# A layer of causal attention and a quantised FFN on 8 cores: M kept in SBUF, transposes by DMA, the FFN kernel in column slabs

**Profile.** One profiled execution on the slowest core, in us unless ns is written; L12 is line 12 of the kernel. 1 busy time (PEld: TensorE's weight loads), 2 busy tenths in 40 slices (PEclk: granted clock), 3 DMA queues, 4 the chain that ended last, 5 costly groups with the idle time before them and its releaser, 6 DMA issues.

```text
span 1683.7 us, 20149 instructions; the slowest of 8 cores (1659.5 to 1683.7 us)
## 1 busy us (share of the span) xinstructions
PE 1477.5 (88%) x7585; PEld 710.6 (42%) x7585; DVE 745.9 (44%) x1167; ACT 360.7 (21%) x424; POOL 92.5 (5%) x157
## 2 busy tenths in 40 slices
PE   5779899988999997774995997999979999969997
PEld 1335455533444443332442443444434444434443
DVE  0036566685593485652861255013640122560036
ACT  0027577501111132222440200101000002100000
POOL 3000100000010000000000001000100000110001
PEclk9989899998999998886997999999979999969999
DMA  9986867898683488997549459854656854762524
GB/s 147 176 193 208 207 203 237 257 339 306 210 284 119 163 182 194 206 227 278 188 163 301 165 224 300 257 178 170 217 213 200 237 163 165 239 246 104 196 76 150
DMA packets 97886, 348.90 MB, mean 207 GB/s; under 512 B 8304, under 2 KB 49408, under 8 KB 72064
## 3 DMA queue, kind: packets, MB, share of 16 engines
q0 software_dynamic: 25760, 137.42, 30.6%
q1 hardware_dynamic: 49376, 168.25, 30.6%
q10 hardware_dynamic: 22656, 41.95, 6.9%
HBM read 288.88 MB, written 92.29 MB: 226 GB/s over the span
## 4 chain that ended last, share of the span: by engine, by line
PE 64%; DMA 23%; DVE 4%; issue 3%; ACT 3%; another core or an unknown queue 2%; POOL 0%; ACTq 0%; SPq 0%; DVEq 0%; POOLq 0%
PE pspool L662 15%; PE pspool L630 12%; PE pspool L681 10%; PE pspool L573 9%; PE pspool L548 8%; DMA mS<-pool 7%; PE pspool L601 7%; DMA xnTx<-pool 6%; DMA qpS<-pool 5%; PE pspool L533 2%; DMA out<-pool 2%; DMA pool<-nyS 1%; DMA pool<-wk 1%; PE pspool L643 1%
## 5 line engine op out<-in xcount | busy, mean ns | idle before, releaser
L548 PE MATMUL pspool<-pool 128*128 128x512 bf16 x1024 | 242.9, 396 | 35.5 <-DMA pool<-wk 18.4
L662 PE MATMUL pspool<-pool 128*128 128x512 bf16 (+3 forms) x1280 | 244.2, 355 | 14.8 <-DVE pool L998 11.1
L630 PE MATMUL pspool<-pool 128*128 128x512 bf16 x1024 | 225.5, 382 | 17.4 <-DMA pool<-xnTx 17.4
L573 PE MATMUL pspool<-pool 128*128 128x512 bf16 x1024 | 227.3, 385 | 13.4 <-ACT pool L695 13.4
L681 PE MATMUL pspool<-pool 128*128 128x512 bf16 x1024 | 223.1, 380 | 5.0 <-DVE pool L998 3.3
L601 PE MATMUL pspool<-pool 128*128 128x512 bf16 x1024 | 226.8, 383 | 0.0
L662 PEld LDWEIGHTS pspool<-pool 128*128 128x128 bf16 x1280 | 122.1, 100 | 137.4 <-issue 26.6
L548 PEld LDWEIGHTS pspool<-pool 128*128 128x128 bf16 x1024 | 101.3, 101 | 163.1 <-issue 59.9
L573 PEld LDWEIGHTS pspool<-pool 128*128 128x128 bf16 x1024 | 101.1, 99 | 137.6 <-issue 21.4
L630 PEld LDWEIGHTS pspool<-pool 128*128 128x128 bf16 x1024 | 100.6, 98 | 138.4 <-issue 21.5
L681 PEld LDWEIGHTS pspool<-pool 128*128 128x128 bf16 x1024 | 100.2, 98 | 126.9 <-issue 7.6
(11 more groups left out here) (84 smaller groups left out, 918.6 us busy)
## 6 DMA issues: line engine op xcount, KB each, us to landing
pool<-xo POOLq DMA_DIRECT2D x32, 1024.0 KB, 9.0
pool<-fker POOLq DMA_DIRECT2D x32, 1024.0 KB, 9.1
pool<-wvS SPq DMA_DIRECT2D x32, 1024.0 KB, 7.0
pool<-xnS SPq DMA_DIRECT2D x32, 1024.0 KB, 7.5
pool<-xnTo SPq DMA_DIRECT2D x20, 1024.0 KB, 9.6
pool<-xnTx SPq DMA_DIRECT2D x20, 1024.0 KB, 10.9
xnS<-pool ACTq DMA_DIRECT2D x32, 512.0 KB, 4.3
pool<-xx POOLq DMA_DIRECT2D x16, 1024.0 KB, 9.9
```

Of the source, the lines that this page charges most:

```text
L548: p = t.matmul(m.bank(b), u.wq[e][:, 128 * c:128 * c + 128], wk[:, 512 * c:512 * c + 512], start=c == 0, stop=c == NCH - 1)
L573: p = t.matmul(chunk3(m.bank(b), 256), u.slab[z % 3][:, 256 * c + 128 * h:256 * c + 128 * h + 128], rhs, start=c == 0, stop=c == NCH - 1)
L630: p = t.matmul(m.bank(bk), lhs, keys[:, c, :], start=c == 0, stop=c == NCH - 1)
L662: p = t.matmul(out, xn[:, 4 * (b - b0) + k, 128 * e:128 * e + 128], rhs, start=b == 0 and k == 0, stop=last and b == b0 + nb - 1 and k == 3)
```

**Timings so far.**

| quantity | before |
|---|---|
| time, median of 3 runs | 1694.03 us (1688.02 to 1846.49) |
| time of the profiled execution | 1685.27 us |
| its span, slowest core | 1683.7 us (the eight: 1659.5 to 1683.7) |
| TensorE matmul busy | 1477.5 us, 88% |
| VectorE busy | 745.9 us, 44% |
| ScalarE busy | 360.7 us, 21% |
| DMA, mean over the span | 207 GB/s |
| mean granted TensorE clock, slowest core | 0.938 |

**Task.**

```python
# x: (4, 4096, 2048) f32; Wk, Wq, Wv, ffn kernel: 2048 x 2048
xn = (x - mean(x)) / sqrt(var(x) + 1e-5)              # per row
K, Q, V = xn @ Wk.T, xn @ Wq.T, xn @ Wv.T
scores = Q @ K.T / sqrt(2048); causal mask; probs = softmax(scores)
attn = round(probs @ V * 1e4) / 1e4
# fake_quant(t, 8 bits, axis): clip(round(t / s), -127, 127) * s, s = max|t| / 127
ffn = fake_quant(relu(fake_quant(xn, -1) @ fake_quant(kernel, 0) + fake_quant(bias, -1)), -1)
out = x + attn + ffn
```

**Modification.**

- M is evicted straight into SBUF (16 tiles) and read from there; its trip through HBM is gone. The M stage uses eight banks, and its first eight jobs advance together, piece by piece, as the weights arrive.
- xn and the quantised xn (nx) are stored in HBM row by row, and DMAs with transpose=True on SyncE's queue bring them to SBUF transposed, 256 x 128 elements at a time; the transposes of line 533 are gone.
- The FFN kernel is read once, in eight slabs of 256 columns, and each slab has its maximum, its scales (through HBM) and its quantisation in turn. GpSimd adds the bias.
- Wv is cast on its way into the ring, which has four buffers and is filled from two queues.
- The E stages are gone: transposes of P stand between the matmuls of a D or H job (P_PLACES), and ScalarE copies them out.

```diff
-ORDER = [("D", 0), ("D", 1), ("E", 0), ("F", 0), ("E", 1), ("H", 0), ("F", 1), ("D", 2), ("H", 1),
-         ("E", 2), ("F", 2), ("D", 3), ("H", 2), ("E", 3), ("F", 3), ("H", 3)]
+ORDER = [("D", 0), ("D", 1), ("F", 0), ("H", 0), ("F", 1), ("D", 2), ("H", 1), ("F", 2), ("D", 3), ("H", 2),
+         ("F", 3), ("H", 3)]
+
+P_PLACES = {("D", 1): (0, range(4, 10), (8,)), ("H", 0): (1, range(1, 15), (8,)),
+            ("H", 1): (2, range(4, 15), (5, 11)), ("H", 2): (3, range(5, 15), (4, 9, 14))}
+
+PIECES = [(0, 1), (1, 1), (2, 2), (4, 2), (6, 2), (8, 2), (10, 2), (12, 2), (14, 2)]
+B_BANKS = (0, 1, 2, 3, 6, 7)
...
-    d.mS = nc.dram_tensor("mS", [8, 128, 16, 256], BF16, kind="Internal").ap()
-    d.xnS = nc.dram_tensor("xnS", [4, 128, 32, 512], BF16, kind="Internal").ap()
+    d.xnS = nc.dram_tensor("xnS", [S, E], BF16, kind="Internal").ap()
...
+def ring_load(q, d, u, item):
+
+    stage, G, part, z, loaded, _, released = item
+    dst = u.ring[z]
+    if released:
+        q.wait_ge(released[0], released[1])
+    if stage == "D":
+        d3 = chunk3(dst, 512)
+        q.dma_start(out=d3[:, :, 0:256], in_=d.xnTo[part]).then_inc(loaded, 16)
+        q.dma_start(out=d3[:, :, 256:512], in_=d.xnTx[part]).then_inc(loaded, 16)
+    elif stage == "F":
+        es, b, nb = part
+        for h in range(2):
+            rows = d.xnS[512 * b + 256 * nb * h:512 * b + 256 * nb * (h + 1), 512 * es:512 * es + 512]
+            q.dma_start(out=chunk3(dst[:, 1024 * nb * h:1024 * nb * (h + 1)], 512),
+                        in_=rows.rearrange("(k p) e -> p k e", p=128)).then_inc(loaded, 16)
+    else:
+        for h in range(2):
+            q.dma_start(out=chunk3(dst[:, 4096 * h:4096 * h + 4096], 512),
+                        in_=d.wv[part, :, 8 * h:8 * h + 8, :]).then_inc(loaded, 16)
+
+
...
+    def load_xnT(G):
+
+        for k in range(2):
+            q.wait_ge(s.xns[k], 16 * (2 * G + 2))
+        for b in (2 * G, 2 * G + 1):
+            for c in range(NCH):
+                q.dma_start(out=u.xnT[G % 2][:, 512 * c + 256 * (b % 2):512 * c + 256 * (b % 2) + 256],
+                            in_=d.xnS[512 * b:512 * b + 256, 128 * c:128 * c + 128],
+                            transpose=True).then_inc(s.xnT[G % 2], 16)
+
+    def store_xnT(G):
+        q.wait_ge(s.xnT[G % 2], 512 * (G // 2 + 1))
+        for b in (2 * G, 2 * G + 1):
+            q.dma_start(out=d.xnTo[b], in_=chunk3(u.xnT[G % 2], 512)[:, :, 256 * (b % 2):256 * (b % 2) + 256]
+                        ).then_inc(s.xto, 16)
+
+    def load_nx(k):
+
+        for c in range(NCH):
+            q.dma_start(out=u.nxl[k % 2][:, 256 * c:256 * c + 256],
+                        in_=d.nxS[256 * k:256 * k + 256, 128 * c:128 * c + 128],
+                        transpose=True).then_inc(s.nxl[k % 2], 16)
+
+    def load_other(k):
+
+        for z in range(2):
+            q.wait_ge(s.xns[z], 16 * (NT // 2 + k + 1))
+        if k:
+            q.wait_ge(s.xtx, 16 * k)
+        for c in range(NCH):
+            q.dma_start(out=u.xoT[:, 256 * c:256 * c + 256],
+                        in_=d.xnS[512 * k + 256:512 * k + 512, 128 * c:128 * c + 128],
+                        transpose=True).then_inc(s.xoT, 16)
 
...
+    q.wait_ge(s.pA, 48)
+    load_xnT(0)
+    store_xnT(0)
+    q.wait_ge(s.pA, 64)
+    load_xnT(1)
+    store_xnT(1)
+    for G in (2, 3):
+        q.wait_ge(s.pB, 16 * (G - 1))
+        q.wait_ge(s.xto, 32 * (G - 1))
+        load_xnT(G)
+        store_xnT(G)
...
+    for k in range(NT // 2):
+        if k + 2 < NT // 2:
+            q.wait_ge(s.pC, 8 * (k + 1))
+            load_nx(k + 2)
+        load_other(k)
+        if k == 5:
             q.wait_ge(s.xtx, 32)
-            load_item(0)
-            load_item(1)
...
+    def load_fk(z):
+        g.dma_start(out=chunk3(u.fk[z % 2], 256), in_=d.fker[z]).then_inc(s.fk[z % 2], 16)
+
+    g.wait_ge(s.anx, NT)
+    load_fk(0)
     for k in range(2):
         g.wait_ge(s.xns[k], 128)
-    g.dma_start(out=u.rcb, in_=d.rowS[1:2, :].partition_broadcast(128)).then_inc(s.rows, 16)
-    g.dma_start(out=u.scb, in_=d.rowS[0:1, :].partition_broadcast(128)).then_inc(s.rows, 16)
-    for c in range(3, 16):
-        g.wait_ge(s.dnk, c - 2)
-        g.dma_start(out=u.x[(32 + c) % 3], in_=d.fker[c]).then_inc(s.x[(32 + c) % 3], 16)
+        g.wait_ge(s.nxs[k], 128)
+    load_fk(1)
+    for z in range(8):
+        g.wait_ge(s.dsc, z + 1)
+        for t in range(2):
+            g.dma_start(out=d.rowS[t, z].rearrange("h p -> p h"), in_=u.scales[z % 2][:, 2 * t:2 * t + 2],
+                        allow_slow_non_contiguous=True).then_inc(s.rows, 16)
+        g.wait_ge(s.rows, 64 * z + 32)
+        for t, dst in ((0, u.scb[:, 256 * z:256 * z + 256]), (1, u.rcb[z % 2])):
+            g.dma_start(out=dst, in_=d.rowS[t, z:z + 1].rearrange("o h p -> o (h p)").partition_broadcast(128)
+                        ).then_inc(s.rows, 16)
+        if 1 <= z and z + 1 < 8:
+            g.wait_ge(s.ank, z)
+            load_fk(z + 1)
...
-    def transpose_tile(src, k):
-
-        for h in range(2):
-            bank_free(6 + h)
-            for c in range(8):
-                p = t.transpose(m.bankb(6 + h)[:, 128 * c:128 * c + 128],
-                                src[:, 1024 * h + 128 * c:1024 * h + 128 * c + 128], u.identb)
-            p.then_inc(s.ptr, 1)
-            copied[6 + h] = (s.atr, k + h + 1)
-
-
...
+    for z, (c0, n) in enumerate(PIECES):
+        t.wait_ge(s.wk0[z], 16)
+        t.wait_ge(s.wq0[z], 16)
+        for c in range(c0, c0 + n):
+            for e in range(8):
+                p = t.matmul(m.bank(e), u.wq0[:, 1024 * c + 128 * e:1024 * c + 128 * e + 128],
+                             u.wk[0][:, 512 * c:512 * c + 512], start=c == 0, stop=c == NCH - 1)
+                if c == NCH - 1:
+                    p.then_inc(s.pA, 1)
...
+    def transpose_p(G, i):
+        j, b = p_groups(G)[i]
+        k = p_groups_before(G) + i
+        if b == 0:
+            t.wait_ge(s.aexp, exps_until(G, j))
+        bank_free(6 + k % 2)
+        for c in range(2 if half_block(G, j, b) else 4):
+            p = t.transpose(m.bankb(6 + k % 2)[:, 128 * c:128 * c + 128],
+                            u.sb[:, home(G, b), j, 128 * c:128 * c + 128], u.identb)
+        p.then_inc(s.pE, 1)
+        copied[6 + k % 2] = (s.aE, k + 1)
+
...
+                    if c == NCH - 1:
+                        p.then_inc(s.pD, 1)
+                    if (i, c) in places:
+                        transpose_p(Ge, places[(i, c)])
...
+        a.wait_ge(s.pA, i + 1)
+        a.activation(u.m[i % 16][:, 512 * (i // 16):512 * (i // 16) + 512], m.bank(i % 8), AF.Copy).then_inc(s.aM, 1)
...
+        if i % 6 == 1 and 13 <= i <= 55:
+            z = (i - 13) // 6
+            a.wait_ge(s.dfk, z + 1)
+            a.activation(chunk3(u.nk, E)[:, :, 256 * z:256 * z + 256], chunk3(u.fk[z % 2], 256), AF.Copy,
+                         bias=-MAGIC).then_inc(s.ank, 1)
...
+    def slab_max(z):
+        if z == 0:
+            for h in range(2):
+                v.wait_ge(s.nxs[h], 128)
+        v.wait_ge(s.fk[z % 2], 16 * (z // 2 + 1))
+        v.tensor_reduce(u.scb[:, 256 * z:256 * z + 256], u.fk[z % 2].rearrange("p (c f) -> p f c", c=16), axis=AX.X,
+                        op=ALU.max, apply_absolute_value=True).then_inc(s.dmx, 1)
+
...
+    def slab_quant(z, k):
+        x = chunk3(u.fk[z % 2], 256)
+        v.wait_ge(s.rows, 64 * (z + 1))
+        v.tensor_tensor(x, x, u.rcb[z % 2].rearrange("p (o f) -> p o f", o=1).broadcast_to([128, 16, 256]),
+                        op=ALU.mult).then_inc(s.dch, 1)
+        v.wait_ge(s.dch, k + 1)
+        v.tensor_scalar(x, x, MAGIC, None, op0=ALU.add).then_inc(s.dfk, 1)
+        return k + 1
+
+    slab_max(0)
+    k = slab_scales(0, k)
+    for z in range(8):
+        if z + 1 < 8:
+            slab_max(z + 1)
+        k = slab_quant(z, k)
+        if z + 1 < 8:
+            k = slab_scales(z + 1, k)
```

More of the change, by code:

```diff
@@ L91, in buffers @@
     v.rsc = [m.const(4), m.const(4)]
-    v.wq = [m.bf16("Q", 4 * e, E) for e in range(16)]
+    v.wq0 = m.bf16("Q", 0, 16 * 1024)
+    v.wq = [m.bf16("Q", 32 + 4 * e, E) for e in range(8)]
     v.wk = [m.bf16("R", 16 * k, 4 * E) for k in range(2)]
+    v.m = [m.bf16("X", 4 * e, E) for e in range(16)]
     v.x = [m.f32("R", 32 + 8 * k, E) for k in range(3)]
     v.xnb = [m.bf16("R", 56 + 4 * k, E) for k in range(2)]
-    v.nxb = m.bf16("R", 64, E)
-    v.nxT = m.bf16("R", 68, E)
+    v.nxb = [m.bf16("R", 64 + 4 * k, E) for k in range(2)]
+    v.xnT = [m.bf16("R", 16 * k, 4 * E) for k in range(2)]
+    v.fk = [m.f32("R", 32 + 16 * k, 2 * E) for k in range(2)]
+    v.scb = m.f32("R", 64, E)
     v.stage = [m.bf16("R", 72 + k, 512) for k in range(3)]
[L100 to L111, removed]
+    v.nk = m.bf16("Q", 0, 16 * E)
+    v.bqb = m.f32("R", 32, E)
+    v.nxl = [m.bf16("R", 8 * k, 2 * E) for k in range(2)]
+    v.y = [m.f32("R", 40 + 8 * k, E) for k in range(2)]
+    v.nyb = [m.bf16("R", 56 + 4 * k, E) for k in range(2)]
```

(229 more changed lines are left out.)

420 lines of the change are left out of this document (152 added, 268 removed).

**Outcome.** The edit cost 17.4% of the run time.

The kernel became slower: 1984.4 us (median of 4 runs, 1979.6 to 1990.6), 1.174 times the kernel before (95% interval 1.166 to 1.182). Two of the four runs of the kernel before (1798.6 and 1846.5 us) fell into a slower state of the chip, and the ratio is taken without them. The profiled execution has a span of 1989.1 us against 1683.7.

The account below looks back on a forecast made before the run. With TensorE busy 88% of 1683.7 us, the kernel was taken as bound by matmuls plus gaps from its own bookkeeping. 1684 - 171 removed = 1513, plus 35 and 40 gives 1588, say 1585 us, range 1490 to 1700.

Parts of the forecast that it names:

- 5 slabs late by 7, +35: Q' stage: FFN kernel in eight slabs through two buffers, 28 us a slab against 21.3 us for six jobs, adding 35 us.
- The links that were listed: Q' stage, per slab: 2 MB load about 13 us, two VectorE passes over 4096 elements 9, rounding pass and cast about 6.
- +40: FFN stage: 224 transposing DMAs take 294 us against 227 us of matmuls; some may run past the stage, adding 40 us.
- 171 us: Removed: transposes of line 533 (56 us), waits for their copies (71), waits for copies of P's transposes (28), M-stage eviction waits (16).
- 28 were counted on: Transposes of P: 28 us of waits for VectorE's copies removed, since the transposes now stand inside other jobs.
- The strongest way to a slower kernel: FFN stage: a transposing DMA takes 2.2 us, the stage lasts 490 us instead of 227, total about 1813 us; slower: chance 0.15.

**Why the prediction was wrong.**

The prediction was 1585 us, 6% faster; measured were 1984 us, 17% slower.

**The cause.** The FFN kernel is quantised in eight slabs during the Q' stage, and the scales of each slab go to HBM as 512 pieces of 4 bytes before they are read back as rows. This store took 34 to 52 us for 2 KB in all, eight times, in a chain in which each slab waits for the one before. With the scales transposed on TensorE and stored as four rows of 512 bytes, and nothing else changed, the kernel took 1725.8 instead of 1984.4 us: 259 of the 290 us lost against 1694 are this store. The Q' stage, 243 us long in the kernel before, fell from 605 to 337 us, and TensorE's wait for the slab maximum from 305 to 82.5. With the scales in 128 pieces of 16 bytes instead, the kernel took 1705.5 us in one run.

**The step that failed.** The prediction said that a slab costs 28 us (load, maximum, scaling and cast in turn) against 21.3 us of matmuls, 5 slabs late by 7, +35. It listed the links of the chain and left out one, the way of the scales through HBM, though the diff shows it with a flag that calls it slow. A slab took 67 to 81 us, and the Q' stage grew by 362 us where 35 were forecast. The links that were listed came out near their prices once the store was mended: the load of 2 MB 11.8 us where 13 were expected (17.2 beside the 4-byte stores), scaling and rounding 6.7 and the cast 3.6 where about 11 were; only the maximum took 7.0 where 4.6 were. With rows of 512 bytes a slab still takes 35 to 41 us and the wait for it is 82.5 us, with pieces of 16 bytes it is 57.6: the term would have had to be +58 to +83, not +35. Part of the 82.5 is the experiment's own, since its transpose of the scales stands behind three jobs of matmuls.

**Its indirect costs.** While these stores run, other transfers are slow: a Q' store of 128 KB landed after a median of 17.4 us, and after 4.2 with the rows of 512 bytes; a store of transposed xn after 29.8 and 10.5. ScalarE waited 315 us in the Q' stage for its staging buffers, and 42 with the rows, and TensorE's wait for ScalarE behind it was 48.5 and 5.6 us. TensorE stood idle so long that its granted clock was on the mean 0.70 of 2.4 GHz in that stage (the lower level, 1.2 GHz, is 0.50), against 0.87 with the rows and 0.96 in the kernel before. That is no large cost in itself: the 1024 matmuls of Q' were busy for 244.2 us, against 239.4 with the rows and 227.3 in the kernel before. The Trainium skill says that a transfer needs 512 bytes for line rate and that below this the engines read, modify and write ("DMA: Bandwidth & Descriptors", Specifications). The traces agree in direction: 4.4 us for four rows of 512 bytes and 39.6 for 512 pieces of 4; that 128 pieces of 16 bytes took 7.3 us shows that the threshold is not all of it. No trace shows the reading and modifying itself.

**The transposing DMAs.** The prediction gave them 1.3 us each, so 294 us for the 224 of the FFN stage against 227 us of matmuls, and counted +40. The price was nearly right, by luck: it took 82 ns a packet from the stores of another queue, whose packets have 1.85 KB. The packets of the last 32 transposes took 21 ns each (8640 in 21.9% of 16 engines' 52 us), 0.36 us of the sixteen engines for each DMA; what takes the time is the queue that issues them, a median of 1.23 us for one and 1.47 on the mean over the 224. In the FFN stage sixteen of nx and sixteen of the other core's rows take 45 to 51 us, and eight jobs of matmuls take 28. The view of SyncE's queue over time (start, us):

```profile
947.65 25.21 SPq L429 DMA_TRANSPOSE pool<-nxS  x16
973.06 20.03 SPq L440 DMA_TRANSPOSE pool<-xnS  x16
```

TensorE waited 86 us for nx in that stage, and then 66 us for the second group's Q', whose load stands in the same queue behind the last 32. With plain DMAs of the same bytes, one for sixteen, the kernel took 1863.7 us in one run, 121 less; on top of the mended store the same edit took it from 1725.8 to 1598.0, 128 less. This term should have been +120 to +130: too little was counted for an overrun that the prediction itself put at 67 us, and nothing for what waits in the queue behind it. Of the 66 us, 40 stay even with plain DMAs; no term stood for them.

**What was removed.** The prediction took 171 us off, for 768 transposes, the waits for their copies, and waits for evictions. The transposes and the waits for their copies are gone, the waits for evictions in the M stage fell from 16 to 9 us, and more went than was forecast. With the store mended and plain DMAs in place of the transposing ones the kernel took 1598.0 us, 0.943 of the kernel before, with 92 us of waiting for slabs and 40 for Q' still in it: the span is 87 us shorter although the Q' stage is 94 longer and the wait of 40 is new, so some 221 us were removed. The surplus of 50 us stands mainly in the last stretch, which went from 798 to 712 us where 28 were counted on, the waits of the transposes of P for their copies. TensorE's idle time in it fell from 78 to 16 us, and its busy time from 720 to 696 at a granted clock of 0.99 instead of 0.94. Which part of the change did this was not tried.

**The other side.** The strongest way to a slower kernel was named as slow transposing DMAs, at 2.2 us each. The outcome was slower, but by another link: with the store mended and the transposing DMAs kept, the kernel is 1.8% slower than the one before.

**What to carry to other kernels.**

When a chain of small steps is put beside a bound engine, list every link from the diff, the smallest transfers too, and price a transfer by its pieces, not by its bytes: 2 KB in pieces of 4 bytes cost more than a load of 2 MB. A vector that stands along the partitions can be transposed on TensorE (0.3 us here) and stored as rows; the transpose then has to stand where the chain does not wait for it. A queue that issues many small DMAs delays whatever stands behind them in it, so what it costs has to be looked for in the program order behind them as well as beside them.

**What the runs showed of the hardware.**

- Stores of 4-byte pieces to HBM slow down transfers of other queues. ScalarE's queue moves the same bytes in the Q' stage with either store. Its packets take 20.1% of the sixteen engines' 605 us beside the 4-byte stores (first line) and 9.7% of their 337 us beside the rows of 512 bytes (second line), 3.7 times the time for the same work (with plain DMAs in place of the transposing ones, and the 4-byte stores kept, 19.4% of 603 us):

```profile
q10 hardware_dynamic: 9216, 8.79, 20.1%
...
q10 hardware_dynamic: 9216, 8.79, 9.7%
...
270.00:607.00 337.00, 238.79 (x1033) 105.53 (x1032) 124.15 (x79) 68.60 (x77) 17.41 (x33) 0.87 0.63 132
```

  The 73 GB/s of the one stage and the 132 of the other (third line) are no measure of it: both moved 44 MB, in 605 and in 337 us.

- A transposing DMA of 256 x 128 bf16 elements holds the queue for 1.23 us, that is 64 KB in 1.23 us, 53 GB/s. The view of the DMA engines from 1204 to 1256 us, in 40 slices (busy share in tenths, then GB/s), has the last 32 of them, in the last third alone: 51 GB/s with the engines 0.2 busy, so the limit there is the issuing queue. The Trainium skill says that such DMAs are as fast as regular ones ("Advanced Engine Details and Errata", X-Bar Transpose (TRN2)); with one DMA for each 64 KB these runs do not show it, and the measurement decides. Larger ones were not tried, and what the engines would reach with a faster queue is not shown.

```profile
DMA  5679899699999999999940990222222222222220
GB/s 211 63 255 403 184 214 140 60 212 309 173 352 342 253 329 378 370 365 160 207 98 6 422 378 0 51 51 51 51 51 51 51 51 51 51 52 54 52 51 0
```

The transposes of nx, in the view of their line (ns least, median, most; first and last start in us):

```profile
L429 SPq DMA_TRANSPOSE pool<-nxS x128: 1150/1228/10784, 748.8 to 1159.6; - x128
```

- VectorE's maximum over a view of 128 x 4096 f32 with the reduced axis outermost took 7.0 us; a multiplication of 4096 elements took 4.4, and a reduction of 2048 that lie side by side 2.29. That the order of the view is the reason is the nearest explanation, and no run tried another order.
